# A recurrence of 4,096 steps: 128x512 products into a spare PSUM bank behind each step, and one accumulator where there were two

### What is the reference?

```python
# weighted sum over all rows (z is the normalised x)
msg = z @ W + B
sens = exp(-(1.0 / r - 1.0) ** 2 / (2.0 * 0.5 * 0.5))      # r: the distance matrix
x = x + where(r < 1.0, sens, 0.0) @ msg
# LSTM over the 4,096 rows, one after the other
gates = x_t @ W_ih.T + b_ih + b_hh + h @ W_hh.T
i, f, g, o = split(gates, 4)
c = sigmoid(f) * c + sigmoid(i) * tanh(g)
h = sigmoid(o) * tanh(c)
# then: prefix and suffix sums over h, a second neighbour product,
# attention with 4 heads, and 8 experts of which each row uses 2
```

### Which lines change?

Behind each step's own work TensorE runs three float16 products of 128x128 weights with 512 columns, or one in the steps in which a product of the weighted sum stands; they begin 16 places ahead of the first step. They write a PSUM bank that nothing reads. The two accumulators of the weighted sum become one, so that the first product of a tile waits until the tile before has been added to x.

```diff
--- before.py
+++ after.py
@@ -385,7 +385,8 @@
         shifted = ph.sb("shifted", [P, 1], I32)
         inv = [ph.sb(f"inv{i}", [P, 1]) for i in range(2)]
         sq, left = ph.sb("sq", [P, 1]), ph.sb("left", [P, 1])
-        acc = [ph.ps(f"acc{i}", [P, P]) for i in range(2)]
+        acc = ph.ps("acc", [P, P])
+        idle = ph.ps("idle", [P, G])
         tp = ph.ps("tp", [P, P])
         loaded = [ph.sem(f"loaded{j}") for j in range(NRING)]
         dist_ready, rec_ready = ph.sem("dist_ready"), ph.sem("rec_ready")
@@ -450,9 +451,9 @@
                     t = q // QPT
                     pe.wait_ge(wt_ready, QUAD * q + r + 1)
                     first = q % QPT == 0 and r == 0
-                    if first and t >= 2:
-                        pe.wait_ge(x_added, t - 1)
-                    nc.tensor.matmul(acc[t % 2][:, :], wt[:, q % 2, r, :], T.msg[:, (q % QPT) * QUAD + r, :],
+                    if first and t >= 1:
+                        pe.wait_ge(x_added, t)
+                    nc.tensor.matmul(acc[:, :], wt[:, q % 2, r, :], T.msg[:, (q % QPT) * QUAD + r, :],
                                      start=first, stop=True, skip_group_check=True).then_inc(multiplied, 1)
                 t = tile_at(v, 11, 15)
                 if t is not None:
@@ -468,11 +469,20 @@
                             pe.wait_ge(tanh_o_ready, (t - 1) * P)
                     input_gates(t, i)
 
+            def keep_clocked(v):
+                quad = quad_at(v, 2)
+                runs = 1 if quad is not None and v % PERIOD < QUAD else 3
+                if v >= LAG - 16:
+                    for _ in range(runs):
+                        nc.tensor.matmul(idle[:, :], wrec[:, 0, 0, :], wrec[:, 0, :, :].rearrange("p g m -> p (g m)"),
+                                         start=True, stop=True)
+
             pe.wait_ge(weights_ready, 1)
             for v in range(LAG + N):
                 if v >= LAG:
                     step(v - LAG)
                 beside(v)
+                keep_clocked(v)
 
         @block.scalar
         def _(act):
@@ -607,7 +617,7 @@
                 t = tile_at(v, 9, 14)
                 if t is not None:
                     dve.wait_ge(multiplied, (t + 1) * NT)
-                    nc.vector.tensor_tensor(T.x[:, t, :], T.x[:, t, :], acc[t % 2][:, :], ALU.add).then_inc(x_added, 1)
+                    nc.vector.tensor_tensor(T.x[:, t, :], T.x[:, t, :], acc[:, :], ALU.add).then_inc(x_added, 1)
                 t = tile_at(v, 9, 15)
                 if t is not None:
                     dve.wait_ge(x_added, t + 1)
```

### What does the profiler show before the change?

The page is one execution under the profiler, slowest core; times in us unless marked ns, Lnnn a source line. Parts: engine busy times, 40 slices in busy tenths (PEclk is TensorE's granted clock), DMA queues, the critical chain, the costliest instruction groups (busy, mean ns, idle before and its releaser), DMA issues. The chain is left out here.

```text
span 8221.7 us, 184444 instructions
## 1 busy us (share of the span) xinstructions
PE 4932.7 (60%) x58839; PEld 3253.2 (40%) x58912; DVE 5540.9 (67%) x30793; ACT 3013.1 (37%) x14890; POOL 312.8 (4%) x566
## 2 busy tenths in 40 slices
PE   4555555555555555555555555554368699899799
PEld 3444444444444444444444444443334222444344
DVE  7666666666666666666666666666466779777644
ACT  3333333333333333333333333333210600577333
POOL 0000000000000000000000000000000700000011
PEclk6555555555555555555555555555579879999899
DMA  1000000000000000000000000000036000000000
GB/s 43 13 13 13 13 13 13 13 13 13 13 13 13 13 13 13 12 13 13 13 13 13 13 13 13 13 13 3 2 122 207 25 0 0 2 0 0 23 4 5
DMA packets 87484, 160.01 MB, mean 19 GB/s; under 512 B 7415, under 2 KB 17567, under 8 KB 86561
## 3 DMA queue, kind: packets, MB, share of 16 engines
q1 hardware_dynamic: 86561, 148.83, 5.8%
HBM read 146.71 MB, written 2.10 MB: 18 GB/s over the span
## 5 line engine op out<-in xcount | busy, mean ns | idle before, releaser
L432 PE MATMUL lstm_gates<-lstm_h_parts,lstm_wrec 128*128 128x1 f16 x36864 | 2080.3, 170 | 2896.7 <-DVE lstm_h_parts L577 2888.5
L432 PEld LDWEIGHTS lstm_gates<-lstm_h_parts,lstm_wrec 128*128 128x128 f16 x36864 | 1630.5, 107 | 3499.2 <-DVE lstm_h_parts L577 3488.4
L488 ACT ACTIVATE lstm_tanhs<-lstm_gates 128x3 f32<-128x3 f32 x4096 | 707.4, 173 | 2771.5 <-PE lstm_gates L432 2771.3
L432 PE MATMUL lstm_gate_o<-lstm_h_parts,lstm_wrec 128*128 128x1 f16 x12288 | 1440.7, 165 | 0.0
L577 DVE SCALAR_TENSOR_TENSOR lstm_h_parts<-lstm_tanh_o,lstm_tanh_c 128x1 f16<-128x1 f32 x4096 | 664.4, 162 | 970.3 <-ACT lstm_tanh_c L494 970.3
L572 DVE SCALAR_TENSOR_TENSOR lstm_terms<-lstm_tanhs 128x2 f32<-128x2 f32 x4096 | 656.1, 160 | 773.5 <-ACT lstm_tanhs L488 549.5
L596 DVE RECIPROCAL lstm_rec<-lstm_dist 128x52 f32<-128x52 f32 (+1 forms) x2560 | 1171.7, 461 | 4.2 <-issue 4.2
L494 ACT ACTIVATE lstm_tanh_c<-lstm_c_twice 128x1 f32<-128x1 f32 x4096 | 700.9, 171 | 947.7 <-DVE lstm_terms L572 947.7
L432 PEld LDWEIGHTS lstm_gate_o<-lstm_h_parts,lstm_wrec 128*128 128x128 f16 x12288 | 961.1, 104 | 0.0
L455 PE MATMUL lstm_acc<-msg,lstm_wt 128*128 128x128 f32 x2048 | 780.9, 488 | 38.1 <-DVE lstm_wt L604 38.1
L583 DVE TENSOR_TENSOR lstm_h_parts<-hid_t,lstm_h_parts 128x1 f16<-128x1 f32 x4096 | 666.5, 163 | 165.6 <-DVE hid_t L579 12.9
(11 more groups left out here) (253 smaller groups left out, 5690.7 us busy)
## 6 DMA issues: line engine op xcount, KB each, us to landing
lstm_ring<-in_adj SPq DMA_DIRECT2D x256, 256.0 KB, 2.7
gnn_ring<-in_adj SPq DMA_DIRECT2D x64, 1024.0 KB, 5.3
w<-in_w SPq DMA_DIRECT2D x2, 1364.0 KB, 8.2
heads_cos<-in_cos SPq DMA_DIRECT2D x32, 64.0 KB, 2.1
heads_sin<-in_sin SPq DMA_DIRECT2D x32, 64.0 KB, 2.0
out<-x SPq DMA_DIRECT2D x8, 256.0 KB, 2.3
w<-in_w SPq DMA_DIRECT2D x2, 512.0 KB
heads_wqk<-in_wqk SPq DMA_DIRECT2D x1, 768.0 KB, 4.3
```

Of the source, the lines that this page charges most:

```text
L432: return nc.tensor.matmul(o, wrec[:, w, g, :], h_parts[:, (n - 1) % NH, k:k + 1], start=False, stop=True, skip_group_check=True)
L488: nc.scalar.activation(tanhs[:, 0:3], gates[t % 2][:, i, :], ACT.Tanh, scale=unscale).then_inc(tanhs_ready, 1)
```

### How fast was the old version?

| | |
|---|---|
| median of three runs | 8220.81 us |
| the profiled execution: its span | 8221.7 us |
| products of the recurrence (line 432), first and last start | 109.0 and 5994.3 us |
| mean granted TensorE clock over the span | 0.615 |
| TensorE busy (matmuls) | 4932.7 us, 60% |
| VectorE busy | 5540.9 us, 67% |
| ScalarE busy | 3013.1 us, 37% |

### Did it help?

Slower: a run takes 1.3% more time than it did.

The kernel became slower: four runs gave a median of 8421.56 us (8324.47 to 8533.95), and the ratio to the kernel before is 1.0133, with a 95% interval of 1.0111 to 1.0155, or about 109 us on 8220.6. Two of the four runs, the profiled one among them, took 168 to 209 us longer than the two that the ratio uses (8324.47 and 8337.53 us); in the profiled one a stage far behind the change, the row maxima, took some 200 us longer than before.

What follows compares the result with a forecast made beforehand. The prediction took 4,096 dependent steps through TensorE, ACT and DVE to bound the time until about 5,994 us. 8,220 us less 55 for the clock, plus 10 ahead, less 5 behind gave 8,175 us, range 8,125 to 8,650.

Steps and rivals of the forecast that it cites:

- a clock that mostly holds: Recurrence: TensorE's clock mostly stays at 2.4 GHz, for a small gain, 8,175 us; faster by over 0.2%: chance 0.50.
- this way to slower: Recurrence: the clock doesn't hold, three of four steps overrun by 0.3 us, about 920 us; slower by over 0.2%: 0.39.
- What the clock is worth: Recurrence steps: 1.42 us at full clock against 1.43 at 1.2 GHz; 0.01 to 0.015 us a step, about 55 us.
- What stands ahead of the first step: Before the recurrence: the products put ahead of the first step cost about 10 us.
- A warm start of the next stage: Behind the recurrence: the next stage starts with the clock up, which returns perhaps 5 us.
- The accumulator: Weighted sum: one accumulator should be free, as a tile's addition lies two steps ahead of the next tile's first product.
- The overrun at 1.2 GHz: Steps with three fillers: about 1.28 us of fillers against 0.90 us of TensorE idle, overrunning by 0.3 to 0.4 us.
- How long the clock stays low: Recurrence: 9,140 us with three of four steps overrunning at 1.2 GHz, some 8,600 us if low half the time.

### Why was the prediction wrong?

The kernel became 1.3% slower because the full clock was not held, and because three 512-column products behind a step (the fillers) fit into it at 2.4 GHz but not at 1.2 GHz. The clock dropped in 243 of the 245 periods of 16 steps in which the weighted sum still runs, each time in or right behind the four steps that ran one filler instead of three. With three behind every step there was no drop and the kernel took 8180.44 us, 0.5% less than the kernel before; with one behind every step the clock stayed at 1.2 GHz, nothing overran, and it took 8223.25 us, the time before.

- **The failed step: "a clock that mostly holds".** It held at 2.4 GHz for most steps (2,879 of 4,095), but that was not enough, because the price of the rest is far larger than the gain. On average a step gains 0.013 us at full clock; a plain step, with three fillers and no other product, loses 0.17 us at low clock (1.60 against 1.43 us). The sum that led to 8,175 us (8,220 less 55 us of gain, 10 lost ahead of the first step, 5 returned behind the last) put the steps at low clock at nothing; they cost 153 us against steps of 1.42 us. The trace before had the warning, a drop in mid-stage after a pause of TensorE, and the prediction named this way to slower and the steps with one filler as the weakest, but gave it the smaller chance (0.39 against 0.50). By these prices (0.013 against 0.17) a low clock in one of ten steps with three fillers already costs more than all the others gain. The measured time lies inside the stated range of 8,125 to 8,650 us only because that range was wide enough for both outcomes.
- **What the clock is worth: right.** The prediction read from the second step of the trace before, which ran at 2.4 GHz, that a full clock shortens a step from 1.43 to 1.42 us, some 55 us in all. Steps at 2.4 GHz took 1.424 us against a mean of 1.437, and with the clock held throughout the recurrence was 53 us shorter. The clock buys little because at either level the last four gate products start 0.27 us after a step's first, when DVE has formed the float16 remainder of the state. Only the stretch from there to the tanh shrinks, from 0.278 to 0.264 us in the median step; the rest of the step is ACT and DVE.
- **What stands ahead of the first step: right.** About 10 us was forecast, and the first tanh came 9.2 us later.
- **A warm start of the next stage: it returned nothing.** Perhaps 5 us was forecast. The clock fell again 4.7 us after the last tanh, before the first product of the next stage (the prefix and suffix sums), and that stage's products ended 54.3 us after that tanh instead of 54.4.
- **The accumulator: right.** It was forecast to cost nothing; with the one accumulator alone and no fillers the ratio was 1.0002 (0.9991 to 1.0014).
- **The overrun at 1.2 GHz: mis-sized.** The prediction put it at 0.3 us in three of four steps. A plain step overran by 0.17 us (1.60 us). The 0.90 us of idle time that the prediction set against 1.28 us of fillers begins only at the modelled end of the last product, 0.17 us after its start, so that the real room was larger. A step that also holds a product of bias or input, which the prediction did not price, overran by 0.78 us (2.21 us).
- **How long the clock stays low: not foreseen in its form.** It was priced as half the time, 8,600 us; half of the prediction's own 920 us on 8,220 would be 8,680. The clock rose again after a few steps with three fillers, and was low for 25% of the recurrence.

On the clock the Trainium skill, "TensorE: Matmul & The Clock Gate", Part 1, says that the array runs at 1.2 GHz by default and that activity releases it to 2.4 GHz. The traces agree: the recurrence without fillers stays at 0.50, and with three behind each step it stays at 1.00; one behind each step was not enough to raise it. The same part of the Trainium skill puts the return to 1.2 GHz down to idleness, in its table of the two states, and in one of its kernels to short pauses that came often between groups of matmuls. Here the pauses were short: 0.36 us in a step of 1.42 us, with 0.47 us of float32 product and 0.38 us of filler beside the step's own products. Two more fillers in these steps took away the pause and added work at once, so the runs do not show which of the two the clock answered to.

The sum closes: 4,095 steps at 1.42 us would save 70 us, the steps at 1.2 GHz give back 118, those that see both 35, small delays at full clock 12, which makes 95 us; with 9 us ahead of the first step that is 104 of the measured 109 us.

### What carries over to other kernels?

Before work is added to raise a clock, take the worth of the clock from a stretch of the same loop that ran at the high level, and set against it what the added work costs when the level is lost: here 0.013 us of gain stood against 0.17 to 0.78 us of loss per step. Such products must either fit into the step at the low clock too, where one behind each step cost and gained nothing, or keep the clock up in every step: here four thin steps of each 16 lost it. Watch the granted clock in windows as short as a few steps; a mean of 0.86 over 200 us looks like success and hides the loss.

### What did the runs show of the hardware?

- The clock fell with TensorE at work. In the steps ahead of each of the 243 drops its longest pause was under 0.45 us in 241 and 0.51 us at most; in the drop shown the steps took 1.42 us and the pauses 0.36 us. With two more 512-column products in those steps, and no pause left in them, the clock stayed at 1.00 for 5831.7 us.
- It rose again in the steps with three such products, at 1.2 GHz and back to back with the step's own; the spells at 1.2 GHz lasted 3.4 to 10.2 us. With one such product behind every step it stayed at 0.50.
- Three products of 128x512 took 0.81 us from the first start to the last modelled end at 2.4 GHz, and 1.44 us at 1.2 GHz. The first six one-column products of a step took 0.16 us at the one level and 0.18 us at the other, from the first start to that of the seventh. So the clock nearly halves the time of wide products and changes the narrow ones by about a tenth.
